# Cross attention's context as four 64x64 tiles in a one-core decoder layer

## What was changed

The scores of a tile's odd sequence are written with each pair's two heads swapped: the product of half `r` goes with the other diagonal block's columns, into the other 64 rows' order (`p ^ odd`). `bd` holds the odd sequences' latent on the other diagonal. The context then uses only the non-zero 64x64 quarters of `bd`: four products of 64 rows by 64 columns a tile, 512 columns long, with a `nop` that carries the wait ahead of each two. ScalarE copies each bank in two halves of 64 partitions, four copies a tile. GpSimd writes the diagonal in four operations instead of two, so the counts that wait for it double.

```diff
@@ -666,7 +666,7 @@
             sp.dma_start(c_all[:, bass.ts(b, TILES), :], rt[:, 3, :, :]).then_inc(s_kept, 16)
 
         def next_kv(b):
-            sp.wait_ge(s_bd, 2 * b + 2)
+            sp.wait_ge(s_bd, 4 * b + 4)
             load_kv(b + 1)
 
         def next_x(b):
@@ -706,10 +706,12 @@
             pool.wait_ge(s_kprod, 3 * b + 3)
             for h in range(2):
                 r = slice(64 * h, 64 * h + 64)
-                if h:
-                    pool.wait_ge(s_bd, 2 * b + 1)
-                pool.tensor_tensor(bd[r, :, 64 * h:64 * h + 64], kv[r], kt[r], ALU.add).then_inc(s_bd, 1)
-            pool.wait_ge(s_bd, 2 * b + 2)
+                for odd in range(2):
+                    o = 64 * (h ^ odd)
+                    if h or odd:
+                        pool.wait_ge(s_bd, 4 * b + 2 * h + odd)
+                    pool.tensor_tensor(bd[r, odd::2, o:o + 64], kv[r, odd::2], kt[r, odd::2], ALU.add).then_inc(s_bd, 1)
+            pool.wait_ge(s_bd, 4 * b + 4)
 
         def linear(b):
             rope_kv(b)
@@ -854,8 +856,11 @@
             def context(t):
                 for h in range(2):
                     act.wait_ge(s_av, 8 * b + 2 * t + h + 1)
-                    act.activation(ct[:, :, 64 * h:64 * h + 64], bank(4 + h).rearrange("p (r s) -> p r s", s=SEQ),
-                                   ACT.Copy).then_inc(s_ct, 1)
+                    for odd in range(2):
+                        r = slice(64 * (h ^ odd), 64 * (h ^ odd) + 64)
+                        ins = act.activation(ct[r, :, 64 * odd:64 * odd + 64],
+                                             ps[r, 4 + h, :].rearrange("p (r s) -> p r s", s=SEQ), ACT.Copy)
+                    ins.then_inc(s_ct, 1)
 
             xout = lambda t: x2T_out(b, t, 5 if following else 7)
             if following:
@@ -1286,7 +1291,7 @@
             mm.then_inc(s_y, 1)
 
         def turn_kv(b, i, f):
-            pe.wait_ge(s_bd, 2 * b + 2)
+            pe.wait_ge(s_bd, 4 * b + 4)
             for q in range(4 * i, 4 * i + 4):
                 mm = pe.transpose(ps[:, f, (q % 4) * P:(q % 4 + 1) * P], bd[:, q, :], ident[:])
             mm.then_inc(s_bdt, 1)
@@ -1449,9 +1454,9 @@
                         i = slice(64 * r, 64 * r + 64)
                         for odd in range(2):
                             c = 256 * (r ^ t // 2) + t % 2 * P + 64 * odd
-                            o = 64 * (p)
+                            o = 64 * (p ^ odd)
                             mm = pe.matmul(ps[64 * odd:64 * odd + 64, r, o:o + 64], lq[i, p, c:c + 64],
-                                           bdT[i, 2 * t + odd, i], start=True, stop=True)
+                                           bdT[i, 2 * t + odd, slice(64 * (r ^ odd), 64 * (r ^ odd) + 64)], start=True, stop=True)
                         if p == PAIRS - 1:
                             mm.then_inc(s_sc, 1)
 
@@ -1474,8 +1479,13 @@
                         pe.wait_ge(s_x2T, 4 * b + 2)
                     if not following and t >= 1:
                         pe.wait_ge(s_ct, 8 * b + 2 * t)
-                    pe.matmul(bank(4 + h), bd[:, 2 * t + h, :], at[:, t % 2, :, 64 * h:64 * h + 64],
-                              start=True, stop=True).then_inc(s_av, 1)
+                    pe.nop(nofuse=True)
+                    i = slice(64 * h, 64 * h + 64)
+                    for odd in range(2):
+                        r = slice(64 * (h ^ odd), 64 * (h ^ odd) + 64)
+                        mm = pe.matmul(ps[r, 4 + h, :], bd[i, 2 * t + odd, r], at[i, t % 2, :, 64 * odd:64 * odd + 64],
+                                       start=True, stop=True)
+                    mm.then_inc(s_av, 1)
 
             def project(t):
                 f = 4 if following else 6
```

## The computation

```python
kv_r   = _apply_rope(kv_c, sin_k, cos_k)                 # (32, 64, 64)
scores = einsum('bhsr,bhlr->bhsl', q_r, k_r)             # W_kr is folded into the query by the kernel
attn   = softmax(scores, axis=-1)
ctx_c  = einsum('bhsl,bld->bhsd', attn, kv_r)            # the context
ctx_lat = einsum('bhsd,hkd->bhsk', ctx_c, w_kc_kv)       # folded with Wo into u_w by the kernel
out    = ctx_lat.transpose(0, 2, 1, 3).reshape(b, s, h * k) @ Wo.T
```

## Where the time went without the edit

| | |
|---|---|
| time, median of 3 runs | 906.95 us (905.99 to 907.01) |
| the profiled execution's own time | 906.57 us |
| its span in the profile | 904.8 us |
| mean granted TensorE clock | 0.984 |
| TensorE busy | 849.5 us, 94% |
| VectorE busy | 636.6 us, 70% |
| ScalarE busy | 280.6 us, 31% |
| GpSimd busy | 126.5 us, 14% |
| chain that ended last | TensorE 81%, VectorE 12%, issue 3%, ScalarE 1%, GpSimd 1% |
| of it the context products (L1477) | 2% |

### One profiled run, no edit

The page is one execution under the profiler, slowest core; times in us unless marked ns, Lnnn a source line. Parts: engine busy times, 40 slices in busy tenths (PEclk is TensorE's granted clock), DMA queues, the critical chain, the costliest instruction groups (busy, mean ns, idle before and its releaser), DMA issues.

```text
span 904.8 us, 15074 instructions
## 1 busy us (share of the span) xinstructions
PE 849.5 (94%) x5696; PEld 669.2 (74%) x5696; DVE 636.6 (70%) x1390; ACT 280.6 (31%) x502; POOL 126.5 (14%) x101
## 2 busy tenths in 40 slices
PE   5989999998999989999797999999999999999994
PEld 4967678675786767777565788888888888888873
DVE  3565787876878788779677876656666666656557
ACT  5521143211431124220353423223332323232232
POOL 2023401333013330133113100000000000000021
PEclk9999999999999999999898999999999999999997
DMA  9210000100001000000310041010302021000001
GB/s 353 97 36 1 1 3 1 47 2 17 3 1 47 1 17 1 1 25 4 125 61 23 1 130 61 23 65 1 111 18 70 0 81 40 23 1 1 1 24 70
DMA packets 12692, 35.90 MB, mean 40 GB/s; under 512 B 1488, under 2 KB 2384, under 8 KB 12112
## 3 DMA queue, kind: packets, MB, share of 16 engines
q1 hardware_dynamic: 12624, 34.98, 11.0%
HBM read 30.33 MB, written 2.36 MB: 36 GB/s over the span
## 4 chain that ended last, share of the span: by engine, by line
PE 81%; DVE 12%; issue 3%; ACT 1%; POOL 1%; DMA 0%; ACTq 0%; DVEq 0%; POOLq 0%; another core or an unknown queue 0%
PE ps L243 20%; PE ps L244 19%; PE ps L245 19%; PE ps L1404 6%; PE ps L1486 4%; PE ps L1477 2%; PE ps L1284 2%; PE ps L1462 1%; PE ps L1453 1%; PE ps L1320 1%; PE ps L1238 1%; POOL roped L727 1%; DVE prod L1028 1%; DVE small L255 1%; DVE stats L927 1%
## 5 line engine op out<-in xcount | busy, mean ns | idle before, releaser
L500 DVE TENSOR_TENSOR su<-sg,ps 128x512 f32<-128x512 f32 x96 | 66.0, 688 | 133.3 <-PE ps L245 132.1
L243 PE MATMUL ps<-y_hi,f_hi 128*128 128x512 f32 x384 | 150.9, 393 | 0.0
L244 PE MATMUL ps<-y_lo,f_hi 128*128 128x512 f32 x384 | 150.0, 391 | 0.0
L245 PE MATMUL ps<-y_hi,f_lo 128*128 128x512 f32 x384 | 150.0, 391 | 0.0
L370 ACT ACTIVATE sg<-ps 128x512 f32<-128x512 f32 x96 | 57.4, 598 | 264.6 <-PE ps L245 264.6
L727 POOL TENSOR_TENSOR roped<-prod 128x512 f32<-128x512 f32 x64 | 80.8, 1285 | 175.8 <-DVE prod L1028 175.8
L1028 DVE TENSOR_TENSOR prod<-ps,ropeq 128x512 f32<-128x512 f32 x128 | 79.4, 683 | 26.8 <-PE ps L245 26.3
L245 PEld LDWEIGHTS ps<-y_hi,f_lo 128*128 128x128 f32 x384 | 72.5, 189 | 15.3
L244 PEld LDWEIGHTS ps<-y_lo,f_hi 128*128 128x128 f32 x384 | 72.5, 189 | 15.0
L243 PEld LDWEIGHTS ps<-y_hi,f_hi 128*128 128x128 f32 x384 | 72.5, 189 | 15.0
L243 PE MATMUL ps<-xT_hi,a_hi 128*128 128x512 f32 x192 | 78.4, 408 | 2.8 <-DVE xT_lo L953 2.8
(11 more groups left out here) (157 smaller groups left out, 1372.2 us busy)
## 6 DMA issues: line engine op xcount, KB each, us to landing
cb<-routing SPq DMA_DIRECT2D x32, 256.0 KB
f_raw<-in_L_ffn_gate_up_proj SPq DMA_DIRECT2D x8, 768.0 KB, 5.3
f_raw<-in_L_ffn_down_proj SPq DMA_DIRECT2D x8, 384.0 KB, 5.9
xb<-in_x SPq DMA_DIRECT2D x4, 512.0 KB, 3.8
lq<-in_L_xattn_Wq SPq DMA_DIRECT2D x1, 2048.0 KB, 13.9
x2T_all<-in_L_xattn_Wo SPq DMA_DIRECT2D x1, 2048.0 KB, 8.0
x2T_all<-x2T SPq DMA_DIRECT2D x4, 512.0 KB, 3.3
out<-res SPq DMA_DIRECT2D x4, 512.0 KB, 2.6
```

Of the source, the lines that this page charges most:

```text
L243: pe.matmul(dst, l_hi, r_hi, start=first, stop=False, skip_group_check=check)
L244: pe.matmul(dst, l_hi, r_lo, start=False, stop=False, skip_group_check=check)
L245: return pe.matmul(dst, l_lo, r_hi, start=False, stop=last, skip_group_check=check)
L500: dve.tensor_tensor(su[:, k % 2], sg[:, k % 2], bank(2 * (k % 2) + 1), ALU.mult).then_inc(s_su, 1)
```

## Forecast, written ahead of the run

The prediction took TensorE as nearly always busy, alternating in cross stages with a softmax on VectorE and ScalarE. Three blocks' 3.2 us plus the last block's 0.7 us made 3.9 us saved: 903.0 us, between 900.2 and 906.0.

## Timing with the edit

Run time stayed within half a per cent, down by 0.28%.

The kernel after takes 903.97 us (median of 10 runs, 902.75 to 904.96), the kernel before 906.91 us in the same series (10 runs, 905.38 to 907.44). The ratio is 0.9972, with a 95% interval of 0.9963 to 0.9981: 2.9 us less, between 0.4% and 0.2%. The profiled execution took 902.75 us, the shortest of the ten; its span is 901.0 us, 3.8 us under that of before.

What follows compares the result with a forecast made beforehand.

Steps and rivals of the forecast that it cites:

- The size of what TensorE saves: Context products of all 16 tiles: from about 2.0 us a tile, 0.75 us saved each, 12 us of TensorE in all.
- Tile 0 passes on about 0.3 us: Cross stage, first tile: tile 1's context must await the copy of its weights, so only about 0.3 us gets through.
- Tiles 1 and 2 pass on 0.4 us each: Cross stage, middle tiles: perhaps 0.4 us each gets through, as VectorE's softmax and activations follow closely.
- Tile 3 gains nothing: Cross stage, last tile: added copies start its projection some 0.6 us later; the next transposes have 0.53 us of slack.
- GpSimd's four operations lie off the path: GpSimd's diagonal: four ops in place of two, about the same total time, claimed to be off the path.
- Three blocks give 3.2 us: First three blocks: about 1.1 us gained in each from tiles 0 to 2, 3.2 us together.
- The last block gives 0.7 us: Last block: VectorE waited 0.92 us for scores behind the first context; 0.7 us of gain was claimed there.
- The strongest way to the other side: Longer copies push tile 3's projection and queued tanh copies by over 1 us a block: 909 us; slower overall had 0.09.

## Review

### Why the prediction was right in sum and wrong in its parts

The main cause of the measured 2.9 us is the last block, not the three blocks before it. With the old form (whole products, two copies a tile) back in the last block alone the ratio to the kernel before was 0.9992 (0.9982 to 1.0002), with the old form back in the first three it was 0.9977 (0.9968 to 0.9986). The second of these runs kept GpSimd's diagonal split in the first three blocks, worth some 0.7 us there by its trace, so the last block gives 1.4 to 2.1 us. In the profiles of before and after it wins 1.3 us at its first context, and the FFN's first matmuls win 1.6 us, because they run at full clock (3.00 us from the last transposes to the logits instead of 4.58 us). The 1.6 us stand in all four profiles with small products in the last block; the 1.3 us only in two, as in the other two (two copies in all tiles, two copies in tile 3 alone) the first context ran wholly at the low clock and 0.5 us or nothing was won there.

- **The size of what TensorE saves: right.** The prediction took 0.75 us a tile and 12 us in all from the times of another group of 64x64 products; the context went from 31.9 to 19.7 us busy, 0.76 us a tile.
- **Tile 0 passes on about 0.3 us: right that nearly all is lost, wrong about what takes it.** It named the copy of the next tile's weights, which the next context would have to wait for. What ended the wait was VectorE's activation of the next block's projection, right behind the context (0.57 us), and 0.1 us got through.
- **Tiles 1 and 2 pass on 0.4 us each, as VectorE follows closely: tile 1 passed on more (0.65 us), tile 2 next to nothing (0.05 us).** The step that failed is the reading of which work the added copies stand in front of. The prediction set them only in front of tile 3's projection, and not in front of the transposes of x2 behind tile 2, which reuse one of the two context banks. They waited 0.39 us for the four copies. With two copies a tile, by giving each sequence a bank of its own, they came 0.55 us sooner after the context in each block, and the kernel took 899.93 us.
- **Tile 3 gains nothing, its late projection being covered by the wait for the layer norm: right where the clock holds.** The projection started late, and where it ran at full clock the stage lost nothing to speak of, since VectorE's layer norm ends last there anyway: with two copies in tile 3 alone the first and third block, from their input transposes to the end of the next block's, took 54.25 and 54.02 us, with four 54.27 and 54.01 us. The step missed is that the longer wait (1.75 us for 0.69 us) can be followed by the low clock: in the second block of the profile the projection took 5.40 us, and the lead fell from 0.89 to 0.20 us over that block. It need not be: with four copies a tile behind the whole products there were three such waits of 1.6 us, and the projection behind each ran at full clock.
- **GpSimd's four operations lie off the path: not quite.** Put alone into the kernel before, they brought the ratio to 0.9993 (0.9983 to 1.0002), not clear of nothing; in the trace VectorE's layer norm beside them ended sooner and TensorE's wait for it was 0.24 to 0.26 us shorter in each of three blocks.
- **Three blocks give 3.2 us (three times its own 1.1 us is 3.3 us): wrong.** With the last block as it was they gave about 0.7 us, not clear of nothing, and whatever the split diagonal gives is in it.
- **The last block gives 0.7 us: too small by a factor of two to three.** It gave 1.4 to 2.1 us. That VectorE's wait for the scores (0.92 us) would go was right. But the term priced the first context at full clock. Before the change these products ran at a granted clock of 0.56 and took 3.4 us; the small ones, at 0.75, took 1.4 us. The 1.6 us at the start of the FFN were not in the sum at all.
- **The strongest way to the other side, 909 us:** the late projection of tile 3 happened as described; where the clock held the time did not follow, because VectorE was the one waited for behind it.

So 903.0 us lay 1 us from the measured 903.97 us by luck: two errors of opposite sign, some 2.5 us too much in the first three blocks and 0.7 to 1.4 us too little in the last, largely cancelled.

The copies are the reason why twelve tiles gave so little. Four copies behind the old, long products changed the time by a ratio of 1.0005 (0.9995 to 1.0016); behind the short ones they cost the difference between 0.9972 and 0.9921, about 4.6 us. A shorter product brings TensorE sooner to the work that needs the bank empty. The Trainium skill says (TensorEngine Tiling (Array Packing), section PSUM Bottleneck) that tiling speeds TensorE up but not the emptying of PSUM, which may become the bottleneck, and that a copy should cover several tiles of a bank. This case's trace agrees: a copy of 64 partitions took 591 ns (median), one of 128 partitions 597 ns, so a copy that covers half the partitions costs the same.

Of the 4.6 us, 1.7 us is seen as the wait behind tile 2 in three blocks, and 1.7 us of the profile after as the slow projection; the rest is not separated. That single executions of one kernel differ by some 2 us, about the price of one such spell at the low clock, limits how finely the time can be split. A part of that lies ahead of the change: the first cross stage's transposes started anywhere from 107.05 to 108.74 us in the eight profiles.

What stays open is why the FFN's first matmuls keep the full clock after the change, and how often the last block's first context falls into the low clock. TensorE's wait just before them is shorter in the profile after (0.81 us, 1.90 us before) and the one ahead of the last projection longer (4.00 us, 3.31 us before), but with two copies in tile 3 alone the wait was 2.27 us and the clock stayed full, so the length of that one wait doesn't decide it.

### What to carry to other kernels

When a product is cut into tiles of the array, choose the banks by what one copy can empty, not by which tile writes them: here one index halved the copies and turned 2.9 us into about 7 us. Price a saving stage by stage, and look for who next writes each bank that a slower copy holds, not only for who reads the copy. A stretch that runs at the low clock before the change is a place to price by itself: the four records of whole products took 3.4 us there and 1.9 us at full clock, the eight of the small ones 2.0 us wholly at the low clock and 1.1 us at full clock, so the cut saved about twice as much there. Where such a spell falls can shift, and an added wait may be followed by another one.

### What the runs showed of the hardware

- With the two 64x64 products that write one bank, in different partitions, taken from different row halves of the array, a tile's context ran as fast as with one row half to a bank: eight records took 1.09 us in either form. The Trainium skill says (TensorEngine Tiling (Array Packing), section Gotcha 1: PSUM Pressure) that different row tiles cannot access the same PSUM bank simultaneously; whether the two did so at the same time can't be seen here, but no time was lost.
- VectorE's layer norm is slower beside GpSimd's additions, and less so beside short ones: with two additions of 64x512 it took 6.37 us from its statistics to the second of its four results, with four of 64x256 6.03 us, though GpSimd itself was busy longer (3.15 us, 2.62 us before). Single small instructions of VectorE, 0.16 us elsewhere, took up to 1.12 us beside the long ones and at most 0.71 us beside the short ones.
